# Attention stack on one core: stationary operands padded to 128 columns, and the count of valid keys with fewer VectorE operations

**Profile.** One profiled execution on the slowest core, in us unless ns is written; L12 is line 12 of the kernel. 1 busy time (PEld: TensorE's weight loads), 2 busy tenths in 40 slices (PEclk: granted clock), 3 DMA queues, 4 the chain that ended last, 5 costly groups with the idle time before them and its releaser, 6 DMA issues.

```text
span 1175.0 us, 26240 instructions
## 1 busy us (share of the span) xinstructions
PE 1059.5 (90%) x10112; PEld 752.0 (64%) x10112; DVE 860.9 (73%) x1948; ACT 700.2 (60%) x1400; POOL 433.7 (37%) x377
## 2 busy tenths in 40 slices
PE   3889999999999999999999999998999999998985
PEld 2567756666677766666677766665667775665642
DVE  2767886777777877776878778777777787777652
ACT  2346665666656666666665656656666565665553
POOL 3124444334233434443333434334323343444322
PEclk7799999999999999999999989999999998999998
DMA  7753332224434323233445333223444432323200
GB/s 151 160 87 52 62 58 38 38 46 82 84 81 86 63 38 56 37 52 59 83 86 88 57 60 51 38 37 55 86 79 92 78 53 38 55 42 51 38 20 18
DMA packets 82370, 74.50 MB, mean 63 GB/s; under 512 B 11668, under 2 KB 82116, under 8 KB 82116
## 3 DMA queue, kind: packets, MB, share of 16 engines
q1 hardware_dynamic: 82248, 72.83, 34.6%
HBM read 17.54 MB, written 4.20 MB: 19 GB/s over the span
## 4 chain that ended last, share of the span: by engine, by line
PE 50%; DVE 29%; DVEq 8%; issue 4%; DMA 4%; ACT 3%; SPq 1%; POOL 1%; ACTq 1%; POOLq 0%
PE pj L540 12%; DVE rowmax L949 11%; PE po L697 8%; DVEq L879 6%; PE pj L548 6%; PE mb L649 5%; PE eb L681 4%; PE pj L707 4%; DVE xn L1015 3%; DMA stack<-len_bias 3%; DVE y L977 2%; DVE keep L912 2%; DVE stats L985 2%; DVE blockmax L946 2%; ACT probs L812 1%
## 5 line engine op out<-in xcount | busy, mean ns | idle before, releaser
L812 ACT ACTIVATE probs<-eb 128x512 f32<-128x512 f32 (+1 forms) x768 | 418.7, 563 | 328.8 <-PE eb L681 185.6
L949 DVE TENSOR_REDUCE rowmax<-mb 128x2 f16<-128x512 f32 x512 | 338.7, 691 | 104.6 <-PE mb L649 94.5
L649 PE MATMUL mb<-stack 65*128 65x256 f16 x1024 | 200.8, 278 | 30.1 <-DVE rowmax L949 27.1
L681 PE MATMUL eb<-stack 66*128 66x256 f16 x1024 | 197.8, 275 | 5.4 <-DMA stack<-negmax 2.0
L445 POOL TENSOR_TENSOR hl<-qk,hl 128x512 f16<-128x512 f32 x96 | 113.7, 1184 | 237.1 <-ACTq L796 236.9
L697 PE MATMUL po<-probs,vt 128*32 128x256 f32 x3072 | 197.5, 376 | 1.0 <-ACT probs L812 1.0
L946 DVE TENSOR_REDUCE blockmax<-mb 128x3 f16<-128x384 f32 x256 | 138.0, 554 | 56.1 <-PE mb L646 51.5
L463 POOL TENSOR_TENSOR rstd<-var_eps,minus_half 128x2 f32<-128x2 f32 x64 | 44.9, 702 | 301.4 <-DVE var_eps L990 301.4
L649 PEld LDWEIGHTS mb<-stack 65*128 65x128 f16 x1024 | 84.0, 98 | 107.0 <-DVE rowmax L949 68.7
L697 PEld LDWEIGHTS po<-probs,vt 128*32 128x32 f32 x3072 | 81.4, 111 | 70.4 <-issue 29.9
L681 PEld LDWEIGHTS eb<-stack 66*128 66x128 f16 x1024 | 96.1, 99 | 27.3 <-ACT probs L812 10.7
(11 more groups left out here) (105 smaller groups left out, 1872.2 us busy)
## 6 DMA issues: line engine op xcount, KB each, us to landing
stack<-hl SPq DMA_DIRECT2D x384, 128.0 KB, 4.2
stage<-in_xT SPq DMA_DIRECT2D x16, 256.0 KB, 3.4
x<-in_x SPq DMA_DIRECT2D x16, 256.0 KB, 2.9
stage<-in_ctxT SPq DMA_DIRECT2D x16, 256.0 KB, 3.4
out_y<-xn SPq DMA_DIRECT2D x16, 256.0 KB, 2.2
rows_sb<-in_rows SPq DMA_DIRECT2D x1, 1408.0 KB, 8.2
w_sb<-in_weights SPq DMA_DIRECT2D x1, 1280.0 KB, 11.5
stack<-negmax SPq DMA_DIRECT2D x48, 8.0 KB, 1.8
```

Source lines behind the costliest of these rows:

```text
L649: mm = pe.matmul(dst[:, t * SEQ:(t + 1) * SEQ], st[rws, 0, h, t * P:(t + 1) * P], st[rws, 1, h, :], start=True, stop=True)
L681: mm = pe.matmul(dst[:, t * SEQ:(t + 1) * SEQ], st[:, 1, h, t * P:(t + 1) * P], st[:, 0, h, :], start=True, stop=True)
L812: act.activation(probs[g % 2][:, h % HG, 0:cols_used], eb[n % 2][:, 0:cols_used], ACT.Exp, scale=SCALE).then_inc(probs_ready, 1)
L949: dve.tensor_reduce(most[:, :, h], src[:].rearrange("p (t k) -> p t k", t=ST), AX_X, ALU.max).then_inc(mb_free, 1)
```

**Timings so far.**

- median of 3 runs: 1177.16 us (1175.89 to 1180.21)
- the profiled execution's own time: 1177.39 us
- its span: 1175.0 us
- TensorE busy: 1059.5 us, 90%
- VectorE busy: 860.9 us, 73%
- ScalarE busy: 700.2 us, 60%
- GpSimd busy: 433.7 us, 37%
- mean granted TensorE clock: 0.966

**Task.**

```python
def _mha(x, kv, Wq, Wk, Wv, mask, causal):
    m = mask[:, None]
    Q = einsum('bsd,hdk->bhsk', x, Wq) * m       # K, V: from kv, in the same way
    energy = einsum('bhsk,bhtk->bhst', Q, K)
    lengths = sum(energy[:, :, 0, :] != 0, axis=-1)
    energy = where(cols >= lengths[:, :, None, None], -inf, energy)
    if causal:
        energy = where(cols[None, :] > cols[:, None], -inf, energy)
    score = softmax(energy / sqrt(dk), axis=-1)
    return einsum('bhst,bhtk->bhsk', score, V) * m

x1 = layernorm(x + _mha(x, x, Wq1, Wk1, Wv1, mask0, causal=True))
x2 = layernorm(x1 + _mha(x1, context, Wq2, Wk2, Wv2, mask1, causal=False))
x3 = layernorm(x2 + (relu(x2 @ fc1.T + b1) * mask0 @ fc2.T + b2) * mask0)
# third block: keys from context, a given key mask, biases, output product Wo, layernorm
```

**Modification.**

- `q0`, `rowmax` and `len_bias` get 128 columns or partitions, set to zero once at the start. The stationary operands of `e0`, `max_T` and `keep_T` so have 128 columns; they wrote 16 of them before (`keep_T` loaded 16 rows). The values products keep their blocks of four heads with 32 columns each.
- `q0_columns` is one tensor_tensor with a broadcast operand, before two tensor_scalar.
- `count` compares and sums in one operation (`accum_out`), and makes the bias row alone; the `keep` row is gone. The semaphore for SyncE's bias transfer is raised by a drain behind it.
- `keep_T` transposes the float16 bias row by a matmul with the float16 identity, and VectorE turns it into 0/1 (equal to zero) as it takes it out of PSUM.

```diff
--- before.py
+++ after.py
@@ -223,15 +223,14 @@
         hl = [sb(f"hl{n}", [P, 2, 2, KT, SEQ], F16) for n in range(2)]
         stack = [sb(f"stack{n}", [STACK_ROWS, 2, HEADS, SEQ], F16) for n in range(STACKS)]
         vt = [sb(f"vt{n}", [P, ST, HEADS, VW]) for n in range(VTILES)]
-        q0 = sb("q0", [P, KT, HEADS])
+        q0 = sb("q0", [P, KT, P])
         nonzero = sb("nonzero", [HEADS, SEQ])
         length = sb("length", [HEADS, 1])
-        keep = sb("keep", [HEADS, SEQ])
-        len_bias = [sb(f"len_bias{n}", [HEADS, SEQ], F16) for n in range(2)]
+        len_bias = [sb(f"len_bias{n}", [P, SEQ], F16) for n in range(2)]
         key_on = sb("key_on", [P, ST])
 
         blockmax = [sb(f"blockmax{n}", [P, HEADS, 3], F16) for n in range(2)]
-        rowmax = [sb(f"rowmax{n}", [P, ST, HEADS], F16) for n in range(2)]
+        rowmax = [sb(f"rowmax{n}", [P, ST, P], F16) for n in range(2)]
         negmax = sb("negmax", [HEADS, SEQ], F16)
         probs = [sb(f"probs{n}", [P, HG, ST * SEQ]) for n in range(2)]
 
@@ -367,7 +366,7 @@
                 row = st[MASK_ROW:MASK_ROW + 1, 1]
                 if layer_of(u) < 2:
                     sp.wait_ge(bias_ready, nth_counted(u))
-                    sp.dma_start(row, len_bias[u % 2][:]).then_inc(ready, 16)
+                    sp.dma_start(row, len_bias[u % 2][0:HEADS]).then_inc(ready, 16)
                 else:
                     src = bias_d[batch_of(u)]
                     sp.dma_start(row, src.unsqueeze(1).broadcast_to([1, HEADS, SEQ])).then_inc(ready, 16)
@@ -617,7 +616,7 @@
 
                     taken(u, "k")
                     pe.wait_ge(q0_ready, nth_counted(u))
-                    product(bank(u, "e0")[0:HEADS, 0:SEQ], lambda k: q0[:, k, :],
+                    product(bank(u, "e0")[:, 0:SEQ], lambda k: q0[:, k, :],
                             lambda k: qk[u % 2][:, 1, k, :]).then_inc(pj_full_dve, 1)
 
                 def keep_T(u):
@@ -625,8 +624,8 @@
                     pe.wait_ge(keep_ready, nth_counted(u))
                     dst = bank(u, "keep_T")
                     for t in range(ST):
-                        mm = pe.transpose(dst[:, t * HEADS:(t + 1) * HEADS], keep[:, t * P:(t + 1) * P],
-                                          ident[0:HEADS, 0:HEADS])
+                        mm = pe.matmul(dst[:, t * P:(t + 1) * P], len_bias[u % 2][:, t * P:(t + 1) * P], ident16[:],
+                                       start=True, stop=True)
                     mm.then_inc(pj_full_dve, 1)
 
                 def maxima(u, h):
@@ -658,7 +657,7 @@
                         pe.wait_ge(mb_free, HEADS * (u + 1))
                     dst = bank(u, "max_T")
                     for t in range(ST):
-                        mm = pe.matmul(dst[0:HEADS, t * P:(t + 1) * P], rowmax[u % 2][:, t, :], ident16[:],
+                        mm = pe.matmul(dst[:, t * P:(t + 1) * P], rowmax[u % 2][:, t, :], ident16[:],
                                        start=True, stop=True)
                     mm.then_inc(pj_full_act, 1)
 
@@ -898,26 +897,25 @@
                 def q0_columns(u):
 
                     dve.wait_ge(q_ready, nth_counted(u))
-                    for m in range(KT):
-                        a = dve.tensor_scalar(q0[:, m, :], headsel[:, m, :], qk[u % 2][:, 0, m, 0:1], None, ALU.mult)
-                    a.then_inc(q0_ready, 1)
+                    dve.tensor_tensor(q0[:, :, 0:HEADS], headsel[:], qk[u % 2][:, 0, :, 0:1].broadcast_to([P, KT, HEADS]),
+                                      ALU.mult).then_inc(q0_ready, 1)
 
                 def count(u):
 
                     src, free = full(u, "e0")
-                    dve.tensor_scalar(nonzero[:], src[0:HEADS, 0:SEQ], 0.0, None, ALU.not_equal).then_inc(free, 1)
+                    dve.tensor_scalar(nonzero[:], src[0:HEADS, 0:SEQ], 0.0, None, ALU.not_equal, ALU.add,
+                                      accum_out=length[:]).then_inc(free, 1)
                     fence()
-                    dve.tensor_reduce(length[:], nonzero[:], AX_X, ALU.add)
-                    fence()
-                    dve.tensor_scalar(keep[:], iota[:], length[:, 0:1], None, ALU.is_lt).then_inc(keep_ready, 1)
-                    dve.tensor_scalar(len_bias[u % 2][:], iota[:], length[:, 0:1], MASKED, ALU.is_ge,
-                                      ALU.mult).then_inc(bias_ready, 1)
+                    dve.tensor_scalar(len_bias[u % 2][0:HEADS], iota[:], length[:, 0:1], MASKED, ALU.is_ge,
+                                      ALU.mult).then_inc(keep_ready, 1)
+                    dve.drain().then_inc(bias_ready, 1)
 
                 def keep_T(u):
 
                     src, free = full(u, "keep_T")
-                    dve.tensor_copy(vt[u % VTILES][:, :, :, DK],
-                                    src[:, 0:ST * HEADS].rearrange("p (t h) -> p t h", t=ST)).then_inc(free, 1)
+                    dve.tensor_scalar(vt[u % VTILES][:, :, :, DK],
+                                      src[:, 0:ST * P].rearrange("p (t h) -> p t h", t=ST)[:, :, 0:HEADS],
+                                      0.0, None, ALU.is_equal).then_inc(free, 1)
 
                 def key_on_and_bias(u):
 
@@ -950,8 +948,8 @@
                                           ALU.max).then_inc(mb_free, 1)
                     if layer_of(u) == 0 and h == HEADS - 1:
                         fence()
-                        dve.tensor_copy(most[:, 0, :], blocks[:, :, 0])
-                        dve.tensor_tensor(most[:, 1, :], blocks[:, :, 1], blocks[:, :, 2],
+                        dve.tensor_copy(most[:, 0, 0:HEADS], blocks[:, :, 0])
+                        dve.tensor_tensor(most[:, 1, 0:HEADS], blocks[:, :, 1], blocks[:, :, 2],
                                           ALU.max).then_inc(rowmax_ready, 1)
 
                 def divide(u):
@@ -1036,6 +1034,10 @@
             dve.memset(stack[0][MASK_ROW:STACK_ROWS, 0], 1.0).then_inc(rows_set, 1)
             dve.memset(vt[0][:, :, :, DK + 1:VW], 0.0)
             dve.memset(ones[:], 1.0)
+            dve.memset(q0[:], 0.0)
+            for n in range(2):
+                dve.memset(rowmax[n][:], 0.0)
+                dve.memset(len_bias[n][:], 0.0)
             def weights_lo(n):
 
                 dve.wait_ge(w_hi, n + 1)
```

**Estimate beforehand.** TensorE (282 of 300 us busy) and VectorE (232) bound the kernel, waiting on each other. Of 54 us less VectorE work, some 35 us on the chain, near 20 us would come back: 1157 us, range 1140 to 1174.

**Outcome.** Change in run time: -2.6%.

The changed kernel took 1143.95 us (median of 4 runs, 1138.78 to 1149.49), the kernel before 1176.7 us beside it: a ratio of 0.9741, 95% interval 0.9694 to 0.9788, faster by 2.6%. The profiled execution took 1142.74 us, with a span of 1140.4 us and a mean granted clock of 0.978.

What follows compares the result with a forecast made beforehand.

Steps and rivals of the forecast that it cites:

- VectorE's part: VectorE's operations in the count and row 0's queries: 54 us less work, some 35 us on the chain, near 20 us gained.
- 52 us of TensorE's idle gaps: TensorE's gaps ended by rowmax (27.1), blockmax (5.9), len_bias transfer (15.5) and keep (3.1 us); a third to a half would return.
- the padding costs TensorE little: TensorE's narrow operands widened: loads 97 to 198 ns stay under 384 ns matmuls; maxima transposes stream at 225 against 224 ns.
- The wider loads: Strongest way to the other side: TensorE's loads exposed, 128 x 0.1 = 13 us, VectorE's gain eaten, about 1190 us; slower 0.07.
- The wait in keep: VectorE's float32 keep averages 833 ns, up to 1324, against 334 for float16 len_bias; the new form should not wait.
- VectorE's saving: VectorE's work in count and queries: 1.7 us less in each of 32 blocks, 54 us in all.
- 1.2 us a counted block: Count on VectorE: reduction (407 ns, gap about 0.08 us) and keep (833 ns) go, one drain of about 0.1 us comes.
- 0.5 us for the queries: Row 0's queries on VectorE: one of two 438 ns operations goes, and probably the rest of their waits.

**Why the prediction was right or wrong.**

The main cause of the measured 2.6% is that the count of valid keys lost its separate reduction on VectorE, with the wait for GpSimd that stood behind it. With the stationary operands narrow as before, the kernel took 1152.43 us, and with that one reduction put back 1179.07 us, more than the kernel before. In both of these keep was gone; the reduction taken out with keep left in was not run. The padding is the second, smaller cause: 1167.0 us against about 1173.2 us when added alone, and 1152.43 us against 1143.95 us when taken away alone, so 6 to 9 us. A part of the whole gain, some 12 to 15 us, goes with a higher clock of TensorE (below).

**Faster, as forecast, and the time (1157 us, range 1140 to 1174) held by its range, but the gain was 33 us and not 20.** The forecast gave VectorE's part some 20 us, and VectorE's operations alone took the time to 0.9816 (0.9755 to 0.9876) of the kernel before, some 21 us. What was missing in the sum is the padding's share.

**That the 20 us came out for VectorE's part is in part luck.** They were taken as a third to a half of 52 us of TensorE's idle gaps, those that ended with rowmax, blockmax, the bias transfer and keep. With VectorE's part alone these gaps fell by 9 us only (to 42.8 us). In the two profiled executions the span fell by 26 us, from 1175.0 to 1149.0 us: 8.5 us of it is idle time, and 17.5 us lies in the matmuls' busy time. An estimated 26 us less at the lower clock level (mean clock 0.966 over 1175.0 us, 0.977 over 1149.0 us) can give up to 13 us of those. The forecast had no term for the clock.

**A step that failed: "the padding costs TensorE little", with no gain for it in the sum.** It was judged by durations of single instructions: a 16-column maxima transpose shows 225 ns, a full one 224 ns. Durations don't show the stall. Starts do: behind the 16-column max_T the next matmul started 0.22 us later, behind the 128-column one 0.12 us, and 0.09 us more stood in front of it. The stall belongs to operands of at most 64 columns or rows next to wider ones (64 columns: 1157.92 us; 96 columns: 1143.71 us, as 128). Of the 112 narrow places of the kernel before (48 max_T, 32 row-0 products, 32 keep_T) not all gain 0.2 us: at 16 of the row-0 products the stall only moved in front of them, behind the values products of 32 columns, and at part of the others another wait covers it. Place by place the starts give 10.2 us, and 8.5 us were measured. The Trainium skill, TensorEngine Tiling (Array Packing), Tiling Modes, says that changing the array's tiling mode drains TensorE, and under Performance Considerations it ties column tiling to a stationary free dimension of at most 64. The trace agrees, with some 0.1 us at each change and the step between 64 and 96; that the narrow operands took such a mode is argued from this, no view names the mode. The values products, blocks of 32 columns in both kernels, pay it too: 0.31 us from a pair of scores matmuls to them, where 0.22 us are normal.

**The wider loads cost something, as forecast, where they come late.** The float32 load of the queries went from 97 to 190 ns. The row-0 product then takes 0.86 or 0.92 us to the next matmul behind scores and mask products, and 0.97 us, as before, behind the values products. With 64 columns, which stall as 16 do and load for 136 ns, the kernel took 5.5 us more than with 16.

**The wait in keep was seen, and its reason was wrong.** The prediction took the wait for a property of the float32 operation, since the float16 one always took some 334 ns. But that one always stood behind the float32 one, when the obstacle was gone. Put first and behind a reduction, the same float16 operation took 821 ns on average, and at 20 of 32 blocks it ended just behind an instruction of GpSimd. What freed it is that it now starts 0.4 to 0.5 us earlier, at the end of one pass of GpSimd over x and ahead of the next: 344 ns. Putting the reduction back gives 416 ns of work and 477 ns of wait a block, 32 x 0.893 = 28.6 us of VectorE's time; measured were 26.6 us of the kernel's. That the two are near each other shows no one-to-one path, since a part of the 26.6 us goes with the clock (below). The Trainium skill, SBUF — State Buffer, SBUF: two separate sides, says that GpSimd and those VectorE instructions that run in a two-port performance mode or read two SBUF inputs share a pair of ports as an exclusive lock, held for a whole instruction by whoever starts first. The trace agrees: 20 of 32 keeps waited until GpSimd's instruction had ended, and ended 0.14 to 0.15 us after it, while the reductions took 406 to 408 ns at all blocks. In the changed kernel 4 of the 32 still lose this race and take 1.35 to 1.40 us, which makes its mean 480 ns.

**The size of VectorE's saving was over-estimated.** Forecast were 1.2 us a counted block and 0.5 us for the queries. The count's operations went from 407 + 407 + 833 + 334 to 407 + 71 + 480 ns, a saving of 1.02 us (1.16 us with the operands narrow, where no bias row waits); the queries went from 2 x 438 to 573 ns, 0.30 us. Their single operation still waits at 14 of 32 blocks (191 ns at the least, 1137 at the most), each time until 0.05 us after a GpSimd instruction that writes hl, the float16 parts of queries and keys. With the two operations back the kernel took 3.5 us longer, which the spread of the runs doesn't settle. What decides is where the work lies, since 13 us of reduction were worth 26.6 us and 10 us of queries at most a few.

**A part of the gain comes by TensorE's clock.** At one mean granted clock, 0.975, a run of the kernel before took 1165.1 us, one with the reduction back 1170.53 us, one with VectorE's part alone 1156.0 us; two of the changed kernel took 1149.49 us at 0.974 and 1145.17 us at 0.976. So some 18 to 21 of the 33 us are there at the same clock (an estimate, the higher figure from a line through all runs), and the other 12 to 15 us go with the higher clock. The clock is no rival that stands by itself: in the kernel before the granted clock was 0.57 over four us that began 2.7 us after TensorE had stood idle for 0.94 us behind a long keep, and it was 1.00 at the same place with the reduction and keep gone. That all of the clock's share comes from such waits is not shown.

**What stays open.** The kernel with the reduction back and keep gone has less VectorE work than the kernel before, and was still slower, by 0.5% (0.2 to 0.8%). Removing keep alone thus gains nothing while the reduction stands, since len_bias inherits the wait; why it is a little slower wasn't tried.

**What to carry to other kernels.**

Before an operation is trusted to be slow by its form, look at what runs on the other engine when it is slow: if it ends where a GpSimd instruction ends, moving its start by half a microsecond can be worth more than a faster form. Judge matmuls with narrow stationary operands by the distance of their starts from both neighbours, not by their durations. Where full-array work lies on both sides of them, give the operand over 64 columns (and over 64 rows), zeros if need be, as long as its load stays hidden. Behind another narrow product the padding only moved the stall here (16 of the 32 row-0 products) and brought nothing.

**What the runs showed of the hardware that was not expected.**

- A stationary operand of 16 or 64 columns, or of 16 or 64 rows, between full ones costs about 0.1 us before and 0.1 us after; one of 96 or 128 doesn't. Behind an operand of 32 columns, 16 columns start 0.11 us earlier than 64 or 128 do.
- Loading a float16 operand of 16, 64, 96 and 128 columns took 87, 109, 125 and 98 ns: the full one is quicker than 64 or 96. In float32 it is 97, 136, 162 and 190 ns, with no such step. The Trainium skill, TensorE: Matmul & The Clock Gate, Weight-path perf modes, has a faster load for exactly 128 columns that aren't float32, and the trace agrees. It did not show in the time (1143.71 us with 96, 1143.95 us with 128).
- Runs of one kernel followed TensorE's mean granted clock (1 is 2.4 GHz): the kernel before took 1180.69 us at 0.960 and 1165.1 us at 0.975, the one with padding alone 1169.88 us at 0.968 and 1157.7 us at 0.980. So 0.01 of mean clock goes with some 10 us. The profiled runs before and after had 0.966 and 0.978. The effect of the padding isn't one of the clock: 64 and 96 columns ran at 0.974 to 0.978 alike, 14 us apart.
